# Softmax maxima carried into K by four contraction rows and a ScalarE copy, instead of one row and a DMA

**Profile.** The page is one execution under the profiler, slowest core; times in us unless marked ns, Lnnn a source line. Parts: engine busy times, 40 slices in busy tenths (PEclk is TensorE's granted clock), DMA queues, the critical chain, the costliest instruction groups (busy, mean ns, idle before and its releaser), DMA issues.

```text
span 519.3 us, 11749 instructions
## 1 busy us (share of the span) xinstructions
PE 492.0 (95%) x4350; PEld 459.1 (88%) x4350; DVE 357.5 (69%) x767; ACT 267.9 (52%) x584; POOL 284.0 (55%) x342
## 2 busy tenths in 40 slices
PE   7879999999898999999989999999999999999996
PEld 6657999999797998888778999899999999999994
DVE  5856787877586777878676878865577565865444
ACT  4466766666465666657784633343334334243331
POOL 6555566666365666553666555643367433954440
PEclk9989999999898999999999999999999999999999
DMA  7684786777768587765111000001000100001001
GB/s 212 182 262 109 204 216 149 179 177 175 155 164 191 150 191 183 168 137 122 25 18 18 0 1 0 3 2 32 1 0 2 33 1 1 0 2 32 1 1 32
DMA packets 50649, 45.83 MB, mean 88 GB/s; under 512 B 33888, under 2 KB 40068, under 8 KB 50593
## 3 DMA queue, kind: packets, MB, share of 16 engines
q1 hardware_dynamic: 40190, 20.82, 17.8%
q0 software_dynamic: 8128, 21.05, 16.0%
q10 hardware_dynamic: 2274, 3.21, 1.9%
HBM read 20.59 MB, written 6.66 MB: 52 GB/s over the span
## 4 chain that ended last, share of the span: by engine, by line
PE 75%; DMA 13%; DVE 7%; ACT 2%; issue 2%; SPq 1%; DVEq 0%; ACTq 0%
PE bank L1353 13%; DMA QS<-crow 10%; PE bank L1357 7%; PE bank L1214 6%; PE bank L1370 6%; PE bank L1405 6%; PE bank L1244 6%; PE bank L1231 5%; PE bank L1196 5%; PE bank L1385 4%; PE bank L1277 2%; PE bank L1388 2%; PE bank L1171 2%; DMA xs<-x 2%; PE bank L1184 2%; PE bank L1320 2%
## 5 line engine op out<-in xcount | busy, mean ns | idle before, releaser
L962 DVE TENSOR_REDUCE nmax<-bank 100x1 f32<-100x361 f32 x256 | 130.5, 530 | 50.2 <-PE bank L1214 44.4
L414 POOL TENSOR_TENSOR awl<-hb,awh 128x400 fp32r<-128x400 f32 x63 | 70.2, 1115 | 109.3 <-ACT awh L620 109.3
L524 ACT ACTIVATE pt<-bank 120x400 f32<-120x400 f32 (+1 forms) x192 | 90.5, 503 | 34.9 <-PE bank L1231 21.0
L620 ACT ACTIVATE awh<-hb 128x400 fp32r<-128x400 f32 x64 | 34.5, 539 | 119.3 <-DVE hb L898 119.1
L1214 PE MATMUL bank<-KS,QS 96*100 96x362 f32 x256 | 88.1, 363 | 4.9 <-DVE nmax L962 4.2
L891 DVE TENSOR_TENSOR hb<-sil,bank 128x400 f32<-128x400 f32 x64 | 36.5, 570 | 72.4 <-PE bank L1370 38.0
L1231 PE MATMUL bank<-QS,KS 97*120 97x200 f32 (+1 forms) x384 | 68.4, 276 | 8.3 <-DMA QS<-crow 7.1
L1231 PEld LDWEIGHTS bank<-QS,KS 97*120 97x120 f32 (+1 forms) x384 | 60.1, 187 | 11.5 <-DMA QS<-crow 9.1
L323 POOL TENSOR_TENSOR cth<-craw,cth 128x724 fp32r<-128x724 f32 x16 | 27.7, 1731 | 73.3 <-ACT cth L470 66.3
L1214 PEld LDWEIGHTS bank<-KS,QS 96*100 96x100 f32 x256 | 42.1, 169 | 13.8 <-DVE nmax L962 6.4
L1196 PE MATMUL bank<-wkv,cth 128*120 128x256 f32 (+1 forms) x288 | 46.7, 292 | 0.0
(11 more groups left out here) (220 smaller groups left out, 1114.6 us busy)
## 6 DMA issues: line engine op xcount, KB each, us to landing
KS<-kn SPq DMA_DIRECT2D x128, 90.5 KB, 2.8
KS<-kn POOLq DMA_DIRECT2D x64, 90.5 KB, 3.7
craw<-ctxT POOLq DMA_DIRECT2D x14, 361.0 KB, 5.9
QS<-q_dram POOLq DMA_DIRECT2D x92, 50.0 KB, 4.4
q_dram<-qn ACTq DMA_DIRECT2D x4, 400.0 KB, 4.1
o_dram<-on SPq DMA_DIRECT2D x16, 100.0 KB
xr<-o_dram SPq DMA_DIRECT2D x16, 100.0 KB
y<-xs SPq DMA_DIRECT2D x8, 200.0 KB
```

What stands on the lines that cost most here:

```text
L414: nc.gpsimd.tensor_tensor(awl[:, g % 2, slot], hb[:, slot], awh[:, g % 2, slot].bitcast(F32), ALU.subtract).then_inc(m["p_awl"], 1)
L524: nc.scalar.activation(pt[0:TW[t], u, :], pT[u % 3][0:TW[t], 0:CS], ACT.Exp, scale=float(DH) ** -0.5).then_inc(m["act_e"], 1)
L962: nc.vector.tensor_reduce(nmax[:, pos:pos + 1], pS[h % 2][0:S, 0:T], AX.X, ALU.max, negate=True).then_inc(m["dve_s"], 1)
```

**Starting point.**

| | value |
|---|---|
| median of three executions | 514.82 us |
| the profiled execution | 521.17 us |
| its span | 519.3 us |
| PE busy | 492.0 us (95%) |
| PE weight load busy | 459.1 us (88%) |
| DVE busy | 357.5 us (69%) |
| ACT busy | 267.9 us (52%) |
| POOL busy | 284.0 us (55%) |
| mean granted clock of TensorE | 0.989 |

**Reference program.**

```python
def attention(query, key, value):              # query = layernorm(x), key = value = ctx
    Q = query @ Wq.T + bq; K = key @ Wk.T + bk; V = value @ Wv.T + bv     # split in 16 heads of 16
    dot = jnp.einsum('bhsd,bhtd->bhst', Q, K) / np.sqrt(16)
    scores = jax.nn.softmax(dot, axis=-1)
    out = jnp.einsum('bhst,bhtd->bhsd', scores, V)
    return out.reshape(B, T_src, 256) @ Wh.T + bh
x = x + jnp.tanh(g_xattn[0]) * attention(layernorm(x), ctx_1024, ctx_1024)
x = x + jnp.tanh(g_ffn[0]) * ffn(layernorm(x))     # 8 experts with low-rank parts, top 2
```

**Patch.** nmax is laid out so that the four heads of the even positions and the four of the odd positions of a half stand together. A half is turned with two transposes of four columns, side by side in the same bank. ScalarE copies the four rows straight into QS rows 96 to 99, once for each group of four heads, and repeats them for both values of j; KS rows 96 to 99 hold one-hot rows in place of ones, so that each head picks its own maximum. The tile crow, its DMA and the DMA's semaphores are gone. The waits for the copies are counted anew (four copies per batch in place of two).

```diff
-        KS[1] = sba("KS1", [97, 4, KT, TP], F32R)
-        QS[1] = sba("QS1", [97, 4, 2, KT, S], F32R)
+        KS[1] = sba("KS1", [96 + MR, 4, KT, TP], F32R)          # MR = 2 * KT = 4
+        QS[1] = sba("QS1", [96 + MR, 4, 2, KT, S], F32R)
...
-            def row_copy(b, half):
-                act.wait_ge(m["pe_cT"], 2 * b + half + 1)
-                wait(act, ("cr_a", "cr_b")[half], 16 * b)
-                nc.scalar.activation(crow[:, half, :], row_bank(b, half)[0:H // 2, 0:S], ACT.Copy).then_inc(m["act_c"], 1)
-
-            def row_send(b, half):
-                act.wait_ge(m["act_c"], 2 * b + half + 1)
-                act.dma_start(QS[b % 3][96:97, 2 * half:2 * half + 2, :, :, :].rearrange("o a b c d -> o (a b c d)").bitcast(F32),
-                              crow[:, half, :].bitcast(F32)).then_inc(m[("cr_a", "cr_b")[half]], 16)
+            def row_out(b, g):
+                act.wait_ge(m["pe_cT"], 2 * b + g // 2 + 1)
+                if b < 3:
+                    act.wait_ge(m["zero"], b + 1)
+                rows = row_bank(b, g // 2)[0:MR, 0:2 * S].rearrange("p (o h s) -> p o h s", o=2, h=1)
+                nc.scalar.activation(QS[b % 3][96:96 + MR, g], spread(rows, 2, KT), ACT.Copy).then_inc(m["act_c"], 1)
...
-                row_out(i, 1)
+                row_out(i, 2)
+                row_out(i, 3)
                 expo(i, 0)
...
                 expo(i, 6)
-                row_copy(i + 1, 0)
+                row_out(i + 1, 0)
                 expo(i, 7)
                 if has_k(i):
                     v_out(b, 1)
+                row_out(i + 1, 1)
                 if i == B - 2:
                     w_high(1)
                 expo(i, 8)
                 expo(i, 9)
-                row_send(i + 1, 0)
...
-            nc.vector.memset(KS[0][96:97].bitcast(F32), 1.0).then_inc(m["ones"], 1)
+            dve.wait_ge(m["ident_ok"], 2)
+            for g in range(4):
+                nc.vector.tensor_copy(KS[0][96:96 + MR, g],
+                                      spread(ident[96:96 + MR, 96 + g % 2 * KT:96 + g % 2 * KT + KT].rearrange("p (j o) -> p j o", o=1), 2, TP)).then_inc(m["ones"], 1)
...
-                pos = h // 4 * 4 + h % 2 * 2 + h % 4 // 2
+                pos = h // 8 * 8 + h % 2 * MR + h % 8 // 2
...
             def row_turn(b, half):
                 wait(pe, "dve_s", H * b + 8 * half + 8)
-                nc.tensor.transpose(row_bank(b, half)[0:H // 2, 0:S], nmax[:, 8 * half:8 * half + 8],
-                                    ident[0:S, 0:S]).then_inc(m["pe_cT"], 1)
+                for odd in range(2):
+                    at = 8 * half + MR * odd
+                    last = nc.tensor.transpose(row_bank(b, half)[0:MR, odd * S:(odd + 1) * S], nmax[:, at:at + MR], ident[0:S, 0:S])
+                last.then_inc(m["pe_cT"], 1)
 
             def st_unit(b, u):
...
-                if u == 0:
-                    wait(pe, "cr_a", 16 * (b + 1))
-                if u == UN // 2:
-                    wait(pe, "cr_b", 16 * (b + 1))
+                if t == 0:
+                    pe.wait_ge(m["act_c"], 4 * b + q + 1)
...
             def on_turn(i):
                 if has_s(i):
-                    wait(pe, "act_c", 2 * i + 3)
+                    pe.wait_ge(m["act_c"], 4 * i + 6)
```

More of the change, by code:

```diff
@@ L27 @@
 UN = NQ * NT
+MR = 2 * KT
 VW = DH + 1
@@ L109, in program @@
         KS, QS = [None] * 3, [None] * 3
-        KS[1] = sba("KS1", [97, 4, KT, TP], F32R)
-        QS[1] = sba("QS1", [97, 4, 2, KT, S], F32R)
+        KS[1] = sba("KS1", [96 + MR, 4, KT, TP], F32R)
+        QS[1] = sba("QS1", [96 + MR, 4, 2, KT, S], F32R)
         kn = sba("kn", [128, 2, 2, KT, TP], F32R)
         for n in (2, 0):
-            KS[n] = sba(f"KS{n}", [97, 4, KT, TP], F32R)
-            QS[n] = sba(f"QS{n}", [97, 4, 2, KT, S], F32R)
+            KS[n] = sba(f"KS{n}", [96 + MR, 4, KT, TP], F32R)
+            QS[n] = sba(f"QS{n}", [96 + MR, 4, 2, KT, S], F32R)
         va = sba("va", [121, 3, NT, H, VW])
@@ L123, in program @@
         nmax = sba("nmax", [S, H])
-        crow = sba("crow", [H // 2, 2, S], F32R)
         osb = sba("osb", [128, NQ, S])
@@ L182, in program @@
                        (a2[:, fs], a2h[:, fs], a2l[:, fs]), (w2[:, fs], w2h[:, fs], w2l[:, fs])]
-        names = ("wq_in wk_in wv_in w_in sm_in cr_a cr_b exp_ok xo xi zero craw_ok ident_ok st0 st1 st2 st3 rstd_ok nmr_ok xb_ok xn_ok xn1_ok xnT_t xnT_ok ones va_ok "
+        names = ("wq_in wk_in wv_in w_in sm_in exp_ok xo xi zero craw_ok ident_ok st0 st1 st2 st3 rstd_ok nmr_ok xb_ok xn_ok xn1_ok xnT_t xnT_ok ones va_ok "
                  "q_mm q_h q_l tg_ok bh_ok tbh_ok wkv_h wkv_l ctx_ha ctx_h ctx_l pe_k act_kh dve_kl pe_v act_v "
@@ L236, in _ @@
             x_load(3)
-            sp.wait_ge(m["ones"], 1)
+            sp.wait_ge(m["ones"], 4)
             for n in range(1, 3):
-                sp.dma_start(KS[n][96:97].rearrange("o g j t -> o (g j t)").bitcast(F32),
-                             KS[0][96:97].rearrange("o g j t -> o (g j t)").bitcast(F32)).then_inc(ones_in, 16)
+                sp.dma_start(KS[n][96:96 + MR].rearrange("o g j t -> o (g j t)").bitcast(F32),
+                             KS[0][96:96 + MR].rearrange("o g j t -> o (g j t)").bitcast(F32)).then_inc(ones_in, 16)
             def k_stack(b, g):
@@ L503, in v_out @@
                                      ACT.Copy).then_inc(m["act_v"], 1)
-            def row_out(b, half):
-                row_copy(b, half)
-                row_send(b, half)
-            def row_copy(b, half):
-                act.wait_ge(m["pe_cT"], 2 * b + half + 1)
-                wait(act, ("cr_a", "cr_b")[half], 16 * b)
-                nc.scalar.activation(crow[:, half, :], row_bank(b, half)[0:H // 2, 0:S], ACT.Copy).then_inc(m["act_c"], 1)
-            def row_send(b, half):
-                act.wait_ge(m["act_c"], 2 * b + half + 1)
-                act.dma_start(QS[b % 3][96:97, 2 * half:2 * half + 2, :, :, :].rearrange("o a b c d -> o (a b c d)").bitcast(F32),
-                              crow[:, half, :].bitcast(F32)).then_inc(m[("cr_a", "cr_b")[half]], 16)
+            def row_out(b, g):
[4 more added lines that the diff above has]
+                nc.scalar.activation(QS[b % 3][96:96 + MR, g], spread(rows, 2, KT), ACT.Copy).then_inc(m["act_c"], 1)
             def expo(b, u):
@@ L569, in _ @@
             row_out(0, 0)
+            row_out(0, 1)
             q_high(2, 1)
@@ L1251, in o_turn @@
                 else:
-                    wait(pe, "act_c", min(2 * i + 1, 2 * B))
+                    wait(pe, "act_c", min(4 * i + 2, 4 * B))
                     wait(pe, "dve_x1", i - 2)
@@ L1285, in token_turn @@
                     if j == 0:
-                        pe.wait_ge(m["act_c"], 2 * (B - 1))
+                        pe.wait_ge(m["act_c"], 4 * (B - 1))
                     else:
@@ L1316, in u_proj @@
                     elif a:
-                        pe.wait_ge(m["act_c"], 2 * B)
+                        pe.wait_ge(m["act_c"], 4 * B)
                     for t, (hw, hc) in enumerate(TERMS):
@@ L1493, in _ @@
             s_head(0, 11)
-            pe.wait_ge(m["act_c"], 1)
+            pe.wait_ge(m["act_c"], 2)
             v_proj(1, 1)
@@ L1513, in body @@
                 wait(pe, "act_v", min(NT * (i + 2), NT * B))
-                wait(pe, "act_c", 2 * i)
+                wait(pe, "act_c", 4 * i)
                 row_turn(i, 1)
@@ L1520, in body @@
                         pe.wait_ge(m["tbh_ok"], 1)
-                    pe.wait_ge(m["act_c"], 2 * i + 1)
+                    pe.wait_ge(m["act_c"], 4 * i + 2)
                     wait(pe, "dve_x1", i - 2)
@@ L1530, in body @@
                 if has_k(i):
-                    pe.wait_ge(m["act_c"], 2 * i + 2)
+                    pe.wait_ge(m["act_c"], 4 * i + 4)
                     k_part(b, 1, 0, 3)
@@ L1590, in last_step @@
                 pe.wait_ge(m["act_v"], NT * B)
-                pe.wait_ge(m["act_c"], 2 * i)
+                pe.wait_ge(m["act_c"], 4 * i)
                 row_turn(i, 1)
```

**Predicted.** TensorE's instruction order was taken to bound the attention steps. 514.8 - 10 (DMA) + 15.5 (turns of xr) + 2.9 (transposes) = 523.2, plus perhaps 0.5 for the start; predicted 522.5 us, range 515.5 to 529.

**Effect.** Slower: a run takes 3.2% more time than it did.

The changed kernel took 533.51 us (median of ten executions, 531.77 to 534.08) against 516.42 us for the kernel before (ten executions, 514.65 to 519.52), a ratio of 1.0315 with a 95% interval of 1.0289 to 1.0342: 17.1 us slower. The forecast was 522.5 us with a range up to 529.

A forecast was written before the change was run, and what follows sets the result against it.

The forecast's parts named there:

- 2.9 us paid for more transposes: On TensorE, thirty-two more small transposes cost about 0.09 us each, adding 2.9 us.
- A stop of some 1.1 us, 14 such turns, 15.5 us: At the turn of xr, TensorE waits for ScalarE's second maxima copy behind V's copy: 1.1 us, 14 times, adding 15.5 us.
- The start may add half a microsecond: In the start of the kernel, before the attention steps, the change may add 0.5 us.
- Without that DMA about 10 us go: In the attention steps, removing the crow-to-QS DMA saves 7.1 us of TensorE stops and 2.4 us of clock drops, called 10.
- ScalarE itself comes out even: Per step on ScalarE, four copies of 0.50 us replace two short copies and two DMA issues, with no net cost.
- The strongest way to the other side: Row copy takes hardly over 0.24 us, stops partly replace VectorE waits: 14 of 0.5 us, 7 us, ending at 513 us.

**Why the prediction was wrong.**

The direction and the main cause were forecast; the size was not: 533.5 us was measured, 11 us above the forecast and outside the range. Two steps failed: the start was given half a microsecond and cost 5.8 us, and the removal of the DMA was to take 10 us off the median, 7.1 us with 2.9 us paid for more transposes, where everything but order and start together took off 0.5.

**The main cause of the slowdown is the place of the second row copy in ScalarE's order.** The turn of xr (TensorE's two transposes of xr, L1267) writes the bank that the maxima's first half lies in. It now waits for two copies of that half, and ScalarE makes the second one behind the copy of V's second tile, which itself waits for the matmuls that TensorE issues just ahead of the turn. With that one copy moved ahead of the V copy, and all work unchanged, the kernel took 520.9 us for 533.5, and one step of its pipeline over the batches 13.8 us for 14.7. The kernel before with nothing changed but its single small copy moved behind the V copy took 524.0 us for 516.4.

- *"A stop of some 1.1 us, 14 such turns, 15.5 us": the place, the number and the cause of the stops are right, the price 2.9 us too high.* Measured were 14.5 us in 14 waits of the matmuls (1.04 us each) and 12.6 us of time gained when the order was mended. The row copy of 4 x 400 took 0.49 us for the 0.50 forecast, though it fills only four partitions.

- *"The start may add half a microsecond": wrong, by 5.3 us.* This term looked only at the row copies and read past the new one-hot rows, four VectorE copies that stand at the head of that engine's order where one memset stood. In the profiled executions the first output matmuls came 6.2 us later. With those copies written about 18 us into the run instead, the kernel took 527.7 us for 533.5, 5.8 us less. The price has three parts in a row: the copies took 5.84 us where the memset had taken 2.47; TensorE therefore stood still 4.4 us in place of 0.8; and its next eight projection matmuls took 5.21 us in place of 2.92, at a granted clock of 0.56 from 13.50 to 18.80 us, where the kernel before had 1.00. The copies themselves are small, 0.53 us each when nothing disturbs them. They ran into GpSimd's clearing of QS: with the clearing put behind them they took 1.88 us together and the kernel 530.2 us.

- *"Without that DMA about 10 us go": wrong against the medians, and the largest miss.* The 7.1 us of waits and the two drops of the clock were read from one execution, which was 4.7 us above the median of its kernel's ten, and then taken off the median. My text saw the difference between the two and still kept the full 10. Without the DMA, and with order and start mended, the kernel took 515.9 us for 516.4: all the rest of the change together was worth 0.5 us (between 2.7 us faster and 0.6 slower), where the forecast had 10 less 2.9 for the transposes, 7.1. In the profiled executions the 15 steps of that mended kernel took 207.6 us for 214.1 in the kernel before, and the two long steps there, 17.2 and 17.6 us, are the ones with stops of 2.1 and 2.4 us for the DMA. The five of its first eleven steps that the DMA never stopped took 13.56 us in the mean, those of the mended kernel 13.8, so something of the change costs about 0.24 us a step. The pair of transposes takes 0.09 us longer than one (0.34 and 0.25), twice a step, and TensorE's weight loads still wait 0.3 us per step for the second row copy, 4.7 us in 14 waits; which of them it is stays open, as the kernel before with only the transposes doubled gave a ratio of 1.0015 (0.9969 to 1.006), which cannot tell 0 from 2.9 us. My estimate from these numbers: with 0.24 us in each of 15 steps, 3.6 us, the DMA's stops were worth 6.5 + 3.6 = 10 us in the profiled execution, as read, and some 5 us in the median one, 4.7 us shorter. No trace of such a median execution was kept, so this is not shown.

- *"ScalarE itself comes out even": right where it counts.* Its busy time rose by 24.4 us (267.9 to 292.3), but with order and start mended the time came out even.

- *The strongest way to the other side, a row copy hardly longer than 0.24 us and half of the stop hidden, did not happen:* the copy took 0.49 us, and of the 14.5 us of waits 12.6 us were time.

The measured terms add up to 516.4 + 12.6 (order) + 5.8 (start) - 0.5 (the rest) = 534.3, against 533.5 measured; the 0.8 us between them is what the two mends give less together (17.6 us) than singly (18.4). The miss of 11.0 us is 6.6 (the rest, 0.5 gained for 7.1) + 5.3 (start) + 1.6 (the median of three executions, 514.8, that the forecast set out from, for 516.4 of ten) + 1.2 (the forecast of 522.5 lay below its own terms, 523.2 + 0.5) - 2.9 (order) - 0.8. The range was too narrow because it carried no doubt on the start, where I had read no row at all, and hardly any on the worth of the DMA's stops in a median execution.

**What to carry to other kernels.**

When a copy that frees a bank is split in two, look where each part stands in its engine's order and what the instruction ahead of it waits for: if that is the very engine that wants the bank, as here, the split makes a round trip out of it. Read the timeline of the first 20 us for every edit to the set-up, since here four small copies at the head of one engine's order delayed all that followed. And take waits for a DMA off a median only in the size that the median run holds; one profiled execution that is slower than the rest may hold more of them.

**What the runs showed of the hardware.**

VectorE copies and a tensor_scalar from SBUF to SBUF were held while GpSimd ran a memset, far beyond their own length. The copies of 4 x 724 numbers took, in the changed kernel (min/median/max ns)

```profile
L756 DVE CAST KS<-ident x4: 520/1188/3177, 1.5 to 6.8; 4x724 fp32r<-4x724 f32 x4
```

and in the kernel that clears QS behind them

```profile
L757 DVE CAST KS<-ident x4: 526/528/534, 1.5 to 2.9; 4x724 fp32r<-4x724 f32 x4
```

A tensor_scalar of 100 x 4 numbers took 1.09 us until the memset ended, 0.17 us in the kernel before. GpSimd lost time too: the longest of its three memsets took 1.83 us in the changed kernel, 1.43 us where the copies came first. A tensor_scalar and a cast of 128 x 1 and the batch-norm statistics were not held: beside GpSimd's memset they took 0.15 us each and 1.40 us (for four), as in the changed kernel, where all ran after it. VectorE's own memset of 1 x 2896 also ran beside it (2.47 us), with no run to compare it with. This fits the Trainium skill ("SBUF — State Buffer", Who interferes with whom): copies, casts and tensor_scalar in a two-port mode take a port pair that VectorE shares with GpSimd, the one that comes first holds it for its whole instruction and the other is blocked, while an instruction with at most one SBUF input outside those modes does not contend. The traces agree for the copies, the tensor_scalar of 100 x 4 and the statistics; they don't show in which mode an instruction ran, so whether the two of 128 x 1 were outside those modes is not shown.

A ScalarE copy from PSUM cost by its length and not by its partitions: 4 x 400 took 0.49 us, the exponential of 120 x 400 took 0.50 us, and the old 8 x 100 copy 0.24 us. Spreading the maxima over both values of j in the copy thus cost as much as a whole exponential.
